# A four-layer graph network: codes stored as bf16 pairs and read in place, and six of ten source masks made by ScalarE

## The diff under test

Columns 97 and 98 of a record are written by ACT as two equal bf16 in the place of the one f32, and DVE's masks read them from the loaded record. The copies `smd` (one per group of the record stage) and `dm5` (one per group of the neighbour stage) go, with their semaphores. The record's load now waits until ACT's first store of counts of the group five before, since `smK` is copied from it. In the neighbour stage ACT makes `sT` in groups 1, 3, 4, 6, 8 and 9 instead of 1, 3, 5, 7 and 9, and each of those groups loads int8 codes (160 KB for 320 KB).

```diff
+        BY_ACT = [1, 3, 4, 6, 8, 9]
+        BY_DVE = [g for g in range(JG) if g not in BY_ACT]
...
-            return (m_sU, K * 5 + (g + 1) // 2) if g % 2 else (m_sT, K * 5 + g // 2 + 1)
+            return (m_sU, K * len(BY_ACT) + BY_ACT.index(g) + 1) if g in BY_ACT else \
+                (m_sT, K * len(BY_DVE) + BY_DVE.index(g) + 1)
...
-                v.wait_ge(e_sm, c + 1)
+                v.wait_ge(l_b[r], K * 64 + (g // 5 * 32 + 32))
                 reached(v, e_ca, c * 5 - 5)
-                one_hots(soh[:, o, :, :], smd[:, r, :, 0, :], GB, 128, ioA)
-                v.wait_ge(l_b[r], K * 64 + (g // 5 * 32 + 32))
+                one_hots(soh[:, o, :, :], brec_u[:, r, :, 97, :], GB, 128, ioA)
...
-                one_hots(doh[:, o, :, :], smd[:, r, :, 1, :], GB, 256, ioA)
+                one_hots(doh[:, o, :, :], brec_u[:, r, :, 98, :], GB, 256, ioA)
...
-                    if g % 2 == 0:
+                    if g in BY_DVE:
...
-                    v.wait_ge(m_dm, c + 1)
+                    v.wait_ge(k_e[r], K * 32 + (g // 5 * 16 + 16))
                     reached(v, m_sc, c - 4)
-                    one_hots(doh5[:, r, :, :], dm5[:, r, :, :], GB, 256, ioB).then_inc(m_do, 1)
+                    one_hots(doh5[:, r, :, :], erec_u[:, r, :, 98, :], GB, 256, ioB).then_inc(m_do, 1)
...
-                a.copy(rec[:, s, :, 97], srcl[:, bass.ds(ncol(K, s), SB)])
-                a.copy(rec[:, s, :, 98], dlK[:, bass.ds(ncol(K, s), SB)]).then_inc(e_me, 1)
+                a.copy(rec_u[:, s, :, 97, :],
+                       srcl[:, bass.ds(ncol(K, s), SB)].unsqueeze(2).to_broadcast([128, SB, 2]))
+                a.copy(rec_u[:, s, :, 98, :],
+                       dlK[:, bass.ds(ncol(K, s), SB)].unsqueeze(2).to_broadcast([128, SB, 2])).then_inc(e_me, 1)
...
-                a.copy(smK[:, g * GB:(g + 1) * GB], smd[:, g % 5, :, 0, 0])
+                a.wait_ge(l_b[g % 5], K * 64 + (g // 5 * 32 + 32))
+                a.copy(smK[:, g * GB:(g + 1) * GB], brec_u[:, g % 5, :, 97, 1])
...
-                    if not (known and K == NK - 1 and g >= JG - 2):
-                        codes(K + (g + 2) // JG, (g + 2) % JG)
                     a.wait_ge(m_ad, c + 1)
                     reached(a, m_sc, c - 1)
                     a.activation(mpl[:, o, 0, :, :], msum[:, o, :, :], ACT.Relu).then_inc(m_re, 1)
-                    n = g + (2 if o else 3)
-                    if not (known and K == NK - 1 and n >= JG):
-                        (none_away if o else distances)(K + n // JG, n % JG)
+                    for n, part_ in ((g + 2, none_away), (g + 3, distances)):
+                        if n % JG in BY_ACT and not (known and K == NK - 1 and n >= JG):
+                            part_(K + n // JG, n % JG)
...
                 held(sp, e_ag, c - 4)
+                held(sp, e_cv, (c - 5) * 5 + 1)
...
                     held(sp, m_ad, c - 4)
-                    held(sp, m_dm, c - 4)
...
-                    tab, w = (srD8, 64) if g % 2 else (srD, 128)
+                    tab, w = (srD8, 64) if g in BY_ACT else (srD, 128)
```

More of the change, by code:

```diff
@@ L1065, in build @@
         brec = pha("brec", [128, 5, GB, RB], F32)
-        smd = pha("smd", [128, 5, GB, 2, 2], BF16)
         smK = pha("smK", [128, JG * GB], BF16)
@@ L1089, in build @@
         far = phb("far", [128, GB * 128], BF16)
-        dm5 = phb("dm5", [128, 5, GB, 2], BF16)
         doh5 = phb("doh5", [128, 5, GB, 256], BF16)
@@ L1124, in build @@
         brec_u = upper(brec, "p r b (c two) -> p r b c two")
+        rec_u = upper(rec, "p s t (c two) -> p s t c two")
+        erec_u = upper(erec, "p r b (c two) -> p r b c two")
+        zt_u = upper(zt, "p j (c two) -> p j c two")
         rm_u = upper(rm, "p r b (c two) -> p r b c two")
@@ L1156, in build @@
         e_hm = sem("e_hm")
-        (e_sm, e_r1, e_pl, e_ag, e_ad, e_ca, e_cv, e_tp, e_tc) = \
-            [sem(f"g_{k}") for k in ("sm", "r1", "pl", "ag", "ad", "ca", "cv", "tp", "tc")]
+        (e_r1, e_pl, e_ag, e_ad, e_ca, e_cv, e_tp, e_tc) = \
+            [sem(f"g_{k}") for k in ("r1", "pl", "ag", "ad", "ca", "cv", "tp", "tc")]
         l_ea = [sem(f"l_ea{k}") for k in range(3)]
@@ L1176, in build @@
         t_tp, t_cp, t_mm, t_ad = [sem(f"w_{k}") for k in ("tp", "cp", "mm", "ad")]
-        m_sT, m_do, m_ga, m_ad, m_re, m_r1, m_pl, m_sc, m_ev, m_dm = again(10)
+        m_sT, m_do, m_ga, m_ad, m_re, m_r1, m_pl, m_sc, m_ev = again(9)
         m_fr, m_sU = again(2)
@@ L1367, in _ @@
             ch(v.memset(zt[:, :, :], 0.0))
-            ch.put(v.memset(zt[:, :, 97:99], -1.0))
+            ch.put(v.memset(zt_u[:, :, 97:99, :], -1.0))
             ch.put(v.tensor_scalar(qidb[:, :], qiof[:, :], qp[:, :], None, ALU.is_equal))
@@ L2186, in make_dT @@
                 a.activation(dT[:, half], dfar[:, :], ACT.Relu, bias=qonf[:, 0:1], scale=-1.0).then_inc(e_dT, 1)
[L2188 to L2194, removed]
             def bucket(K, g, known):
@@ L2246, in slot @@
                 first = len(gs) - (len(SUMMED[s]) - 1)
-                if known and (K, s) == (1, 1):
-                    places(0, 0)
                 for b, g in gs[:max(first, 0)]:
@@ L2273, in _ @@
                 a.wait_ge(e_qn, qn["x1"])
[L2275 to L2280, removed]
                 def distances(K, g):
@@ L2285, in distances @@
                     a.wait_ge(k_s[r], K * 32 + (g // 5 * 16 + 16))
-                    reached(a, m_sU, K * 5 + g // 2)
+                    reached(a, m_sU, K * len(BY_ACT) + BY_ACT.index(g))
                     a.activation(far[:, 0:nbk(g) * 128], srow_[:, r, 0:nbk(g) * 64].bitcast(I8), ACT.Abs,
@@ L2292, in none_away @@
                     c = K * JG + g
-                    a.wait_ge(m_fr, K * 5 + (g + 1) // 2)
+                    a.wait_ge(m_fr, K * len(BY_ACT) + BY_ACT.index(g) + 1)
                     reached(a, m_ga, c - 4)
@@ L2305, in step @@
                     a.activation(mpl[:, o, 0, :, :], msum[:, o, :, :], ACT.Relu).then_inc(m_re, 1)
-                    n = g + (2 if o else 3)
-                    if not (known and K == NK - 1 and n >= JG):
-                        (none_away if o else distances)(K + n // JG, n % JG)
-                codes(0, 0)
-                codes(0, 1)
+                    for n, part_ in ((g + 2, none_away), (g + 3, distances)):
+                        if n % JG in BY_ACT and not (known and K == NK - 1 and n >= JG):
+                            part_(K + n // JG, n % JG)
                 distances(0, 1)
@@ L2467, in load_codes @@
                     if not (known and K * JG + g < 5):
-                        hold(sp, *((m_sT, K * 5 + (g - 3) // 2) if g % 2 else (m_sU, K * 5 + (g - 4) // 2)))
-                    tab, w = (srD8, 64) if g % 2 else (srD, 128)
+                        hold(sp, *rowed(K - (g < 5), (g - 5) % JG))
+                    tab, w = (srD8, 64) if g in BY_ACT else (srD, 128)
                     place = srow_[:, r, 0:nb * w]
-                    sp.dma_start(place.bitcast(U16) if g % 2 else place, tab.rearrange("k j s -> k (j s)")
+                    sp.dma_start(place.bitcast(U16) if g in BY_ACT else place, tab.rearrange("k j s -> k (j s)")
                                  [bass.ds(K, 1), g * GB * w:(g * GB + nb) * w].to_broadcast([128, nb * w])
```

## The program it belongs to

```python
h = jnp.maximum(_layernorm(x), 0.0)          # layer 0: weighted sum, then a 48x48 matmul
x = x + segment_sum(edge_weight[:, None] * h[dst], src, N) @ weight + bias
h = jnp.maximum(_layernorm(x), 0.0)          # layer 1: features of the edge enter
x = x + (1.0 + eps) * h + segment_sum(relu(h[src] + edge_attr_48), dst, N)
h = jnp.maximum(_layernorm(x), 0.0)          # layer 2: two rounds with deg^-1/2 on both sides
x = x + two_rounds(src, dst, h)
h = jnp.maximum(_layernorm(x), 0.0)          # layer 3: one round with deg^-1/2 on both sides
x = x + one_round(src, dst, h)
```

## Baseline

| | before |
|---|---|
| time, median of 3 runs (lowest, highest) | 7738.34 us (7720.37, 7753.0) |
| the profiled execution: time, span | 7749.59 us, 7747.7 us |
| PE, DVE, ACT, POOL busy over the span | 78%, 61%, 51%, 53% |
| granted TensorE clock, mean | 0.869 |

### One profiled run, no edit

The page is one execution under the profiler, slowest core; times in us unless marked ns, Lnnn a source line. Parts: engine busy times, 40 slices in busy tenths (PEclk is TensorE's granted clock), DMA queues, the critical chain, the costliest instruction groups (busy, mean ns, idle before and its releaser), DMA issues.

```text
span 7747.7 us, 266564 instructions
## 1 busy us (share of the span) xinstructions
PE 6020.9 (78%) x100278; PEld 5343.9 (69%) x100279; DVE 4762.6 (61%) x7117; ACT 3981.8 (51%) x6935; POOL 4105.0 (53%) x4193
## 2 busy tenths in 40 slices
PE   4666666666666666666667499999969999999998
PEld 3455555555555555555555488888869999999998
DVE  3677777777777777777778899999940011110000
ACT  2566666666666666666666588888820000003333
POOL 0677777777777777777777388888810000000000
PEclk7787877878787788778778799999989999999999
DMA  6898888888888988888887499999978888889998
GB/s 186 235 264 250 257 257 253 260 252 259 254 256 245 264 249 257 251 253 257 258 253 221 157 318 316 318 316 316 316 234 264 264 281 277 276 254 200 204 201 169
DMA packets 1739304, 1969.72 MB, mean 254 GB/s; under 512 B 896197, under 2 KB 1403383, under 8 KB 1738055
## 3 DMA queue, kind: packets, MB, share of 16 engines
q1 hardware_dynamic: 1333896, 1343.53, 60.5%
q10 hardware_dynamic: 304534, 455.61, 18.9%
q0 software_dynamic: 100000, 158.60, 6.5%
HBM read 1258.29 MB, written 621.93 MB: 243 GB/s over the span
## 4 chain that ended last, share of the span: by engine, by line
PE 46%; issue 15%; DVE 12%; DMA 10%; ACT 9%; ACTq 3%; POOL 3%; DVEq 1%; SPq 1%; POOLq 0%
PE pG L2007 10%; DMA cA<-stg 8%; PE pT L1902 6%; ACT stg L2215 4%; PE pG L1971 3%; PE pT L2007 3%; PE pG L2059 3%; PE pG L2046 2%; PE pT L1906 2%; PE pR L2007 2%; POOL recB L1320 2%; DVE msum L1688 2%; PE pG L1959 2%; PE pG L1858 2%; ACT dfar L2182 2%
## 5 line engine op out<-in xcount | busy, mean ns | idle before, releaser
L1320 POOL DMA_INDIRECT recB<-rec,qpos x3125 | 3064.4, 981 | 1230.4 <-issue 996.6
L1902 PE MATMUL pT<-soh,doh 128*128 128x128 bf16 x10600 | 1648.4, 255 | 904.8 <-ACT stg L2215 861.1
L2215 ACT CAST stg<-pT 128x512 fp8e4<-128x512 f32 x2650 | 1479.3, 585 | 622.5 <-PE pT L1902 494.2
L1902 PEld LDWEIGHTS pT<-soh,doh 128*128 128x128 bf16 x10600 | 981.3, 113 | 1077.5 <-ACT stg L2215 974.8
L1906 PE MATMUL pT<-car,qidb 128*128 128x256 fp8e4 x2597 | 867.9, 334 | 0.0
L1515 DVE TENSOR_REDUCE val<-pG 128x5 f32<-128x490 f32 x628 | 415.5, 662 | 630.5 <-PE pG L1869 628.1
L1971 PE MATMUL pG<-mpl,doh 128*128 128x144 bf16 x10388 | 763.7, 226 | 31.5 <-POOL mpl L1341 22.0
L1507 DVE TENSOR_TENSOR doh<-smd,pG 128x2560 bf16<-128x2560 bf16 x530 | 782.0, 1475 | 0.0
L1507 DVE TENSOR_TENSOR doh<-dm,pG 128x2560 bf16<-128x2560 bf16 x530 | 779.4, 1471 | 1.9 <-ACT dm L2280 1.7
L1971 PEld LDWEIGHTS pG<-mpl,doh 128*128 128x128 bf16 x10388 | 665.9, 96 | 60.7 <-POOL mpl L1341 47.3
L1338 POOL TENSOR_TENSOR mpl<-mpl 128x480 f32<-128x480 f32 x530 | 522.8, 986 | 284.2 <-ACT mpl L2305 283.2
(11 more groups left out here) (248 smaller groups left out, 14872.6 us busy)
## 6 DMA issues: line engine op xcount, KB each, us to landing
recB<-zt ACTq DMA_DIRECT2D x100, 2425.5 KB
brec<-recB SPq DMA_DIRECT2D x477, 495.0 KB
erec<-recB SPq DMA_DIRECT2D x477, 495.0 KB, 5.4
cl<-cA SPq DMA_DIRECT2D x80, 2560.0 KB, 10.7
cA<-stg ACTq DMA_DIRECT2D x530, 320.0 KB
cl<-cA SPq DMA_DIRECT2D x40, 2720.0 KB, 11.2
drow<-dlD SPq DMA_DIRECT2D x157, 640.0 KB
srowB<-srD SPq DMA_DIRECT2D x265, 320.0 KB, 5.8
```

The lines of the kernel that those rows point to most:

```text
L1320: p.indirect_dma_start(recF, bass.IndirectOffsetOnAxis(ap=qpos[:, s, c:c + 1], axis=0), rec[:, s, c, :], None).then_inc(s_sc[s], 16)
L1902: ins = t.matmul(bank[:, h * 256 + b * 128:h * 256 + b * 128 + 128], doh[:, o, 2 * e + b, h * 128:(h + 1) * 128], soh[:, o, 2 * e + b, :], ...
L2215: a.copy(stg[:, o, :, e * 256:(e + 1) * 256], B8[6 + (g * 5 + e) % 2][:, :].rearrange("p (h x) -> p h x", h=2), saturate=False).then_inc(e ...
```

## A guess before measuring

The prediction took POOL to bound the record stage and DVE the neighbour stage. It took 4 us from the first and 30 us from the second: 7738 - 34 = 7704 us, range 7678 to 7732 us.

## Timing with the edit

The edit saved 0.82% of the run time.

| | before | after |
|---|---|---|
| median (lowest, highest), 10 runs each | 7746.56 us (7720.37, 7767.34) | 7680.99 us (7670.87, 7692.3) |
| ratio, 95% interval | | 0.9918 (0.9904 to 0.9932) |
| span of the profiled execution | 7747.7 us | 7680.5 us |
| first to last scatter on POOL | 219.2 to 4296.1: 4076.9 us | 216.3 to 4245.3: 4029.0 us |
| last scatter to first `msum` | 109.0 us | 106.9 us |

The kernel got 0.8% faster, but not where the gain was expected. Of the 67 us between the two spans 48 lie between the first and the last scatter, 10 in the neighbour stage, and 9 in the three stretches around them (before the first scatter, between the two, and after the neighbour stage).

The account below looks back on a forecast made before the run.

Parts of the forecast that it names:

- The record stage was put at 4 us: Record stage, paced by POOL: dropping ACT's copies and DVE's waits counted as 0 to 8 us, 4 us taken.
- the neighbour stage at 30: Neighbour stage, bound by DVE: one source mask in ten groups less, 40 us at most, 30 us taken.
- DVE, ACT and PE have room in the record stage: Record stage: POOL sets the pace, so work taken from the other engines is off the path, 0 to 8 us.
- 30 us of the 40: Neighbour stage: 53 masks fewer on DVE give 40 us at most; 30 us expected, with PE and DMA near their limits.
- the 0.75 reckoned: Neighbour stage: one source mask, 0.80 us long, is worth about 0.75 us of DVE's time per ten groups.
- ACT's uneven turns: Neighbour stage: where ACT's groups follow each other (3 and 4, 8 and 9), PE can wait for a mask.
- put the copies at nothing: Neighbour stage: the copies that go cost DVE nothing, as it waited for them only 1.3 us.
- The way to the other side: Neighbour stage: DVE masks reading codes in place 5% slower cost 39 us; with ACT's uneven turns, about 7750 us.

## Review

### Why the prediction was right in its range and wrong in its sum

**The total.** Forecast were 7704 us in a range of 7678 to 7732, 0.4% faster. Measured were 7681.0 us against 7746.6, 0.9918 (0.9904 to 0.9932). The time lies within the range, 3 us from its edge, and that is luck: two terms were mis-sized and partly balanced. The record stage was put at 4 us and gave 48, the neighbour stage at 30 and gave 10. With the 30 us beside the 48 the time would have been below the range.

**The main cause.** Most of the gain is not that work was taken away but that ACT's code no longer had to be loaded again in every turn of the chunk loop. Before, ACT's instruction queue moved five packets of 8.2 KB in each turn (285 in all), and ACT stood idle for 6.8 us around the jump back, for 1.9 after. The changed loop has 304 instructions for 324, begins 11 instructions earlier, and had no packet in those turns (46 in all). In the first comparison the stall was passed on from ACT's casts to PE's ranking, DVE's positions and POOL's first scatter of a chunk: POOL stood still 68.0 us at 24 chunk starts before and 6.6 us after. (A position says where in the table a record goes; how long before POOL is free the first positions of a chunk are ready is the slack below.) No gap inside the loop was over 5.7 us, so that 4.9 us less stall in every turn would by itself close them to under 2 us in all (an estimate from the list of the 23 gaps).

Three facts tie this to the code and not to the copies that were dropped. First, the changed kernel's loop moved by 35 instructions, and nothing else, brought the packets back (285), and the kernel took 7725.3 us with 39.1 us of gaps; moved by 12 it had the packets too (286), but its positions were still 7.3 us ahead of POOL, and it took 7686.8 us on the same chip. Second, with the old kernel's loop moved by 80 instructions the packets went (46), and on that same chip the positions were ready 12.7 us ahead of POOL with every copy in place, against 13.1 us with neither copies nor packets (and five masks) and 7.3 with packets alone: the packets took some 6 us of slack, the copies 0.4. Third, with the same extra load on ACT (five copies of 1.79 us in each turn) the kernel took 8008.5 us with packets and copies, 7791.8 with copies and no packets, and 7977.2 with packets and no copies. The packets are worth 217 us there, between the old kernel as it was built and the same moved by 80 instructions. The copies and the changed neighbour stage together are worth 31, and up to some 36 more that a longer stall of the last kernel may hide.

The copies may still have a small part of the record stage's gain. Without packets the scatters took 4036.9 us with copies and 4023.6 without, on one chip; no run was made for this alone.

The Trainium skill, page "Runtime: NRT & Kernel Launch", section "Instruction fetch mechanics", says that an engine's instruction memory is a small queue filled by the sequencer's own DMA, and that a taken branch to a target outside it forces a fetch before execution goes on. The idle time right behind the jump, 6.8 us with packets and 1.9 without, agrees. The page also calls the loading ahead "purely sequential", with "no instruction cache that benefits from spatial locality"; here the loops of 304 and, moved, of 324 instructions turned some 50 times without a packet on ACT's queue, so code that was loaded was used again, and the measurement decides.

**The step that failed first: that DVE, ACT and PE have room in the record stage, so that work taken from them is off the path (0 to 8 us).** It rested on busy time over 1554 us: POOL issued one scatter per 1.307 us, and nearly every gap was laid to issue. But the steady beat of POOL in the timeline was 0.96 us and a gap of 0.30, and from start to start the median is 1.263 us. The 0.044 us between that and the mean, times 1189, are 52 us in this stretch. Part of them are longer scatters, but 34 us are what the beats of over 1.66 us have above the median, most of it the long gaps at starts of chunks, which the profile also laid to issue. After the change the same reckoning leaves 27 us, 8 of them from such beats. An engine that is the pace-maker and yet stands still once per turn is waiting for somebody. The room of the others was there on average and not at that point, where ACT had just lost 6.8 us. In place of the 0 to 8 us the runs showed 48, through a stall that the forecast had not looked for and that the change removed by making the loop shorter and moving it.

**The gain depends on the chip or the hour.** When both kernels were run again beside each other, the ratio was 0.9978 (0.9969 to 0.9988): 7676.2 us against 7693.3. The kernel before had its packets and a stall of 6.1 us a turn there too, but its positions were ready 7.6 us ahead of POOL, and no gap arose. In the first comparison they were 1.3 us ahead. The DMA engines were busy 0.88 of the time for 255 GB/s there and 0.85 for 259 in the other, and the changed kernel too had less slack there, 11.1 us for 13.6. That slower transfers took the slack is argued from this and not shown. Nor was the shift alone tried in the conditions of the first comparison: on three later chips the old kernel took 7692 to 7697 us, and on one of these the old kernel moved by 80 instructions gained nothing (7693.4 us against 7692.2). That the packets and not the copies made most of the 48 us is carried by the moved kernels and by those with extra load.

**The neighbour stage: one mask in ten less on DVE, "30 us of the 40".** It gave 10.3 us in the first comparison and 12.7 in the second. The mechanism was right and its size wrong. In the first comparison DVE's busy time per ten groups fell from 998.7 / 42.3 = 23.6 us to 980.7 / 42.6 = 23.0, 0.59 us of the 0.75 reckoned. The rest of it is the slightly longer operations of that execution (649 ns for 642, 1475 for 1470), which the kernel before shows too in another series (647, 1475). And of the 0.59 us, 0.42 came back as a new wait of DVE. It arose where the forecast had said that it might, behind two groups in a row of ACT (8 and 9). PE waited for ACT's mask of group 9, 0.44 us a turn on average for 0.05 before, came late to group 0 of the next turn, and the sum of group 0 waited some 0.4 us for PE. With five masks and the codes in place both waits were gone (0.04 us of PE, none of DVE). Here is one such place after the change:

```profile
4912.93 0.78 PE L1963 MATMUL pG<-xp,sT 128*128 128x48 bf16 x24 [0.43 <-ACT sT L2277]
...
4914.48 1.47 DVE L1512 TENSOR_TENSOR doh<-erec,pG 128x2560 bf16<-128x2560 bf16 x1
4916.37 0.66 DVE L1692 TENSOR_TENSOR msum<-pG,erec 128x480 f32<-128x480 f32 x1 [0.42 <-PE pG L1963]
4916.95 0.81 DVE L1668 TENSOR_TENSOR sT<-srowB,pG 128x1280 bf16<-128x1280 bf16 x1
```

That ACT's uneven turns would take part of the gain was right; a quarter was set aside for it, and it took over half. With ACT back at five masks and the codes still read in place the stage took 1255.5 us, against 1261.4 for the old codes and 1249.3 and 1250.7 for six masks on the same chip: by these the sixth mask gave 5 or 6 us and the dropped copies as much. The forecast had put the copies at nothing because DVE waited only 1.3 us for them. Five profiles of the old codes lie between 1257.9 and 1261.4 us, so theirs may be as little as 2 us, and how they gave it isn't shown.

**The way to the other side: that masks which read their code in place, 396 bytes apart, run slower.** It didn't happen. The mask of 256 columns took 1475 ns in place and 1470 or 1475 from copies, that of 128 columns 814 ns in both kernels.

### What to carry to other kernels

Divide the pace-maker's stretch by its count and compare that with its steady beat in the timeline; a remainder at one point of the turn is a wait, whatever it is laid to. Look at the instruction queues of the page before and after any edit inside a loop: a few instructions more or less, or ahead of the loop, can add or remove a fetch and make the idle time at the jump back 6 to 7 us in place of 2, in every turn, and a gain or loss in time may be that and not the edit's own. A stall takes slack first and time only afterwards, so such a change should be timed in more than one series before its size is believed.

### What the runs showed of the hardware that was not expected

- ACT's loop of 304 instructions ran its turns without a packet where it was built, and with five packets of 8.2 KB a turn after a shift of 12 or of 35 instructions. The loop of 324 had five a turn where it was built and none after a shift of 80. This fits blocks of 128 instructions, of which three touched by a loop stay loaded and four don't, if the loop of 324 as built begins 80 to 91 instructions into a block (worked out from these five builds, not read from them); no other count was tried.
- The same packets on the same chip gave 7686.8 and 7725.3 us, 38 us apart, with the loop moved by 12 and by 35 instructions: with the shift of 35 there was a second stall of 1.7 us a turn inside a group's casts (65.1 us in 38 turns), and the positions were 1.3 us ahead of POOL; with the shift of 12 they were 7.3. That the place of the blocks' edges in the loop made the second stall is argued and not shown.
- The same program took 7746.6 us in one series and 7692 to 7697 in three others, while each series agreed within 0.6%. A ratio taken within one series, however narrow its interval, doesn't hold for the others: 0.9918 and 0.9978 for the same two kernels.
